# Spreading B's rows over the partitions with TensorE, one load for the small parameters, and new orders, in a fused two-layer kernel

**Profiler page.** One profiled execution on the slowest core, in us unless ns is written; L12 is line 12 of the kernel. 1 busy time (PEld: TensorE's weight loads), 2 busy tenths in 40 slices (PEclk: granted clock), 3 DMA queues, 4 the chain that ended last, 5 costly groups with the idle time before them and its releaser, 6 DMA issues.

```text
span 209.7 us, 3113 instructions; the slowest of 8 cores (203.6 to 209.7 us)
## 1 busy us (share of the span) xinstructions
PE 164.0 (78%) x1014; PEld 123.0 (59%) x1014; DVE 137.5 (66%) x262; ACT 129.0 (61%) x328; POOL 118.3 (56%) x83
## 2 busy tenths in 40 slices
...
GB/s 138 207 183 173 266 225 31 125 148 180 207 148 137 166 124 72 116 383 153 0 3 0 0 6 0 0 3 0 0 3 2 0 3 0 3 2 0 3 0 100
DMA packets 10528, 17.36 MB, mean 83 GB/s; under 512 B 1360, under 2 KB 5136, under 8 KB 10512
## 3 DMA queue, kind: packets, MB, share of 16 engines
...
## 4 chain that ended last, share of the span: by engine, by line
PE 44%; POOL 16%; DVE 9%; issue 8%; ACT 4%; DMA 2%; POOLq 0%; SPq 0%; DVEq 0%; ACTq 0%
PE ps L1025 19%; PE ps L1111 7%; PE ps L1158 5%; POOL hs L482 4%; POOL hs L492 4%; POOL th L492 4%; POOL th L482 3%; PE ps L1183 3%; PE ps L1145 3%; PE ps L1147 2%; PE ps L1146 2%; DMA bs<-bc_rows 2%; DVE hs L482 2%; DVE hs L862 1%; DVE stats L873 1%
## 5 line engine op out<-in xcount | busy, mean ns | idle before, releaser
L1049 PE MATMUL ps<-hs,ident 128*128 128x512 f32 x48 | 31.5, 796 | 16.8 <-POOL hs L492 16.8
L730 ACT ACTIVATE ps<-delta,A_neg 128x255 f32<-128x255 f32 x64 | 27.1, 464 | 12.1 <-DVE hs L862 11.4
L862 DVE TENSOR_TENSOR_SCAN hs<-ps,hs 128x512 f32<-128x512 f32 x24 | 28.4, 1213 | 5.2 <-ACT ps L730 3.4
L1049 PEld LDWEIGHTS ps<-hs,ident 128*128 128x128 f32 x48 | 10.8, 243 | 30.1 <-issue 17.4
L801 ACT ACTIVATE P<-ps,nb 128x128 f32<-128x128 f32 (+1 forms) x64 | 24.4, 416 | 1.5 <-DVE nb L965 1.5
L535 POOL TENSOR_TENSOR Kx<-k_parts,head 128x1024 fp32r<-128x1024 f32 x8 | 15.1, 1891 | 9.3 <-PE ps L1147 8.9
L492 POOL TENSOR_TENSOR hs<-hs,cs 128x1024 f32<-128x1024 f32 x8 | 18.9, 2359 | 0.9 <-POOL hs L492 0.5
L913 DVE SCALAR_TENSOR_TENSOR th<-th,ps 128x256 f32<-128x256 f32 x32 | 13.1, 415 | 7.8 <-ACT gate L759 6.6
L1158 PE MATMUL ps<-ident,P 128*128 128x128 f32 x96 | 13.6, 288 | 2.2 <-ACT P L801 2.2
L965 DVE TENSOR_REDUCE nb<-ps 128x2 f32<-128x384 f32 (+1 forms) x24 | 13.6, 595 | 2.2 <-PE ps L1147 2.0
L677 POOL TENSOR_TENSOR rstd<-var_eps,half_neg 128x2 f32<-128x2 f32 (+1 forms) x10 | 6.4, 650 | 14.9 <-DVE var_eps L885 14.7
...
## 6 DMA issues: line engine op xcount, KB each, us to landing
...
```

The lines of the kernel that those rows point to most:

```text
L730: last = act.activation(dA[g % len(dA)][:, h, 1:], delta[j][:, h, 1:], ACT.Exp, scale=A_neg[:, h, i:i + 1])
L862: dve.tensor_tensor_scan(flat, dA[(j * NS + i) % len(dA)].rearrange("p h t -> p (h t)"), flat, 0.0, ALU.mult, ALU.add).then_inc(scn.sem, 1)
L1049: last = nc.tensor.matmul(bankY[:], ident[:], hs_slots[(j * NP + n) % STATES][:, m] .rearrange("p h t -> p (h t)"), start=n == 0 and m == ...
```

**Starting point.**

| | before |
|---|---|
| time, median of 3 runs | 211.45 us |
| lowest and highest run | 211.0 and 222.82 us |
| profiled execution, its own time | 211.41 us |
| its span on the slowest core (core 0) | 209.7 us |
| spans of the eight cores | 203.6 to 209.7 us |
| PE busy | 164.0 us, 78% |
| DVE busy | 137.5 us, 66% |
| ACT busy | 129.0 us, 61% |
| POOL busy | 118.3 us, 56% |

**Reference program.**

```python
def selective_scan(u, delta, A, B, C, D):
    dA = jnp.exp(delta[..., None] * A[None, None])
    dBu = (delta * u)[..., None] * B[:, :, None, :]
    def step(h, inp):
        dA_t, dBu_t, C_t = inp
        h = dA_t * h + dBu_t
        return (h, jnp.einsum('bdn,bn->bd', h, C_t))
    ...
    return y + u * D[None, None, :]

def L0_attn(x, A_log, D, x_proj_w, dt_proj_w, dt_proj_b):
    x_dbl = jnp.einsum('bld,ed->ble', x, x_proj_w)
    delta_r, B, C = x_dbl[..., :128], x_dbl[..., 128:144], x_dbl[..., 144:]
    delta = softplus(jnp.einsum('blr,dr->bld', delta_r, dt_proj_w) + dt_proj_b)
    return selective_scan(x, delta, -jnp.exp(A_log), B, C, D)

x = layernorm(x + L0_attn(x, ...))                       # stages P and S
x = layernorm(x + ternary_ffn(x, W_up, W_gate, W_down))  # stage A
x = layernorm(x + window_attention(x, w_qkv, w_out))     # stage B
x = layernorm(x + silu_ffn(x, w_gate, w_up, w_down))     # stage C
```

**Modification.** TensorE makes B's two rows on all partitions for the ten units whose `dbu` VectorE does (`spread`: a matmul of one column of the identity, repeated 128 times, with the 32 rows of B and C), into one PSUM bank; VectorE then reads du from SBUF and B from PSUM, and ScalarE's copies of du are gone. The six units whose `dbu` GpSimd does (units 2 and 5 of sequence 0, units 1, 3, 5 and 7 of sequence 1; eight before) still load B, through two slots; C has four. `A_log`, dt's bias and D come in one load instead of three, the first sequence's x is loaded first and the second's last of the first loads, and the negated decay rates are made on ScalarE behind the first softplus steps instead of ahead of everything. The orders of all engines are new: among others sequence 0's `relu` and `delta` and the second weight's `sizes` are now on VectorE, two of the sixteen `prod` (0.S.prod.2 and 1.S.prod.5) are on VectorE, and `S.low` is on GpSimd; the first weight's load stands behind the store of the rows and the first load of C.

```diff
 ORDER_TEXT = {
     "pe": """
-        0.P.xproj@0 0.P.bcproj@1 1.P.bcproj@3 1.P.xproj@1 0.P.dtproj@0 1.P.dtproj@1 0.S.scales.0@1 0.S.sum.0
-        0.S.scales.1@1 0.S.scales.2@0 0.S.sum.1 0.S.sum.2 0.S.sum.3 0.S.sum.4 0.S.sum.5 0.S.sum.6 0.S.sum.7
...
+        0.P.bcproj@3 0.P.xproj@3 0.P.dtproj@1 1.P.xproj@3 1.P.dtproj@3 0.S.spread.0 1.P.bcproj@0
+        0.S.spread.1 0.S.spread.3 0.S.sum.0 0.S.scales.0@0 0.S.sum.1 0.S.spread.4 0.S.sum.2 0.S.spread.6
+        0.S.scales.1@1 0.S.sum.3 0.S.spread.7 0.S.sum.4 0.S.sum.5 1.S.spread.0 0.S.sum.6 0.S.scales.2@1
+        0.S.sum.7 1.S.spread.2 0.A.turn_in@3 1.S.sum.0 1.S.spread.4 0.A.turn.0@3 1.S.sum.1 0.A.ffn.0.0@1
...
     "act": """
-        0.P.bcproj 1.P.bcproj 0.P.xproj 0.P.abs 0.P.relu 0.P.exp 1.P.xproj 0.P.ln 1.P.abs 1.P.relu 0.S.dA.0
-        0.S.du 0.S.dA.1 0.S.dA.2 1.P.exp 0.S.ternary.0 1.P.ln 0.S.dA.3 0.S.dA.4 0.S.dA.5 0.S.dA.6
-        0.S.sizes.1 0.S.sizes.2 0.S.ternary.1 0.S.dA.7 0.S.dA.8 0.S.ternary.2 0.S.dA.9 0.S.dA.10 0.S.dA.11
-        0.S.dA.12 0.S.dA.13 0.S.dA.14 0.S.dA.15 1.S.dA.0 1.S.du 1.S.dA.1 0.S.qkv 1.S.dA.2 1.S.dA.3 1.S.dA.4
...
+        0.P.bcproj 0.P.xproj 0.P.abs 1.P.xproj 0.P.exp 0.P.decay 0.P.ln 1.P.abs 1.P.bcproj 0.S.dA.0 0.S.dA.1
+        1.P.exp 0.S.dA.2 1.P.relu 1.P.ln 0.S.dA.3 0.S.dA.4 0.S.dA.5 0.S.dA.6 0.S.dA.7 0.S.dA.8 0.S.dA.9
+        0.S.ternary.0 0.S.dA.10 0.S.sizes.2 0.S.dA.11 0.S.dA.12 0.S.ternary.1 0.S.dA.13 0.S.dA.14 0.S.dA.15
+        1.S.dA.0 1.S.dA.1 1.S.dA.2 1.S.dA.3 0.S.sum 1.S.dA.4 1.S.dA.5 0.S.ternary.2 0.S.qkv 0.A.turn.0
...
     "dve": """
-        0.S.sizes.0 0.S.scales.0 0.S.dbu.0 0.S.state.0 0.S.state.1 0.S.state.2 0.S.state.3 0.S.scales.1
-        0.S.scales.2 0.S.dbu.2 0.S.state.4 0.S.state.5 0.S.state.6 0.S.state.7 0.S.dbu.4 0.S.state.8
-        0.S.state.9 0.S.state.10 0.S.state.11 0.S.state.12 0.S.state.13 0.S.dbu.7 0.S.state.14 0.S.state.15
...
+        0.P.relu 0.S.delta 0.S.dbu.0 0.S.state.0 0.S.dbu.1 0.S.state.1 0.S.sizes.0 0.S.state.2 0.S.state.3
+        0.S.state.4 0.S.dbu.3 0.S.state.5 0.S.state.6 0.S.scales.0 0.S.prod.2 0.S.dbu.4 0.S.state.7
+        0.S.state.8 0.S.sizes.1 0.S.state.9 0.S.scales.1 0.S.dbu.6 0.S.state.10 0.S.state.11 0.S.dbu.7
+        0.S.state.12 0.S.state.13 0.S.state.14 0.S.state.15 1.S.dbu.0 1.S.state.0 0.S.scales.2 1.S.state.1
+        1.S.state.2 1.S.state.3 0.A.norm.0 1.S.dbu.2 0.A.aggr.0 0.A.eps.0 1.S.state.4 0.A.apply.0
...
     "pool": """
-        0.S.delta 0.S.dbu.1 0.S.prod.0 1.S.delta 0.S.prod.1 0.S.dbu.3 0.S.prod.2 0.S.prod.3 0.S.dbu.5
-        0.S.dbu.6 0.S.prod.4 0.S.prod.5 0.S.prod.6 0.S.prod.7 1.S.dbu.1 1.S.prod.0 1.S.prod.1 0.A.norm.0
-        1.S.dbu.3 1.S.prod.2 1.S.prod.3 1.S.dbu.5 1.S.prod.4 1.S.prod.5 0.A.low.0 1.S.dbu.7 1.S.prod.6
...
+        0.S.prod.0 0.S.dbu.2 0.S.prod.1 1.S.delta 0.S.prod.3 0.S.dbu.5 0.S.prod.4 0.S.prod.5 0.S.prod.6
+        0.S.prod.7 1.S.dbu.1 1.S.prod.0 1.S.prod.1 0.A.norm.0 1.S.dbu.3 1.S.prod.2 1.S.dbu.5 1.S.prod.3
+        0.S.low 1.S.dbu.7 0.A.low.1 1.S.prod.4 0.A.low.2 1.S.prod.6 1.S.prod.7 0.A.norm.1 1.A.norm.0
...
     "sp": """
-        0.S.raw.0 0.P.rows 0.S.raw.1 0.S.B.0 0.S.B.1 0.S.C.0 1.P.rows 0.S.raw.2 0.S.C.1 0.S.B.2 0.S.B.3
...
+        0.P.rows 0.S.C.0 0.S.raw.0 0.S.C.1 1.P.rows 0.S.B.2 0.S.raw.1 0.S.C.2 0.S.C.3 0.S.raw.2 0.S.B.5
...
-BANK_DU = 4
+BANK_B = 4
 BANKS_DA = (5, 6, 7)
-SLOTS = 3
+SLOTS_B, SLOTS_C = 2, 4
 STATES = 4
+B_LOADED = [(j, *n) for j, _, kind, *n in ORDERS["pool"] if kind == "dbu"]
+B_SPREAD = [(j, n) for j in range(2) for n in range(NP) if (j, n) not in B_LOADED]
...
+        par = sb("par", [P, DH * (NS + 2)])
...
-        b_dt = sb("b_dt", [P, DH])
+        b_dt = par[:, DH * NS:DH * NS + DH]
...
-        cs = [sb(f"cs{n}", [P, 2, T]) for n in range(2)] + [gate2[:, 0]]
+        cs = [sb(f"cs{n}", [P, 2, T]) for n in range(2)] + [gate2[:, 0], gate2[:, 1]]
...
-        bs = [at_place("bs0", [P, 2, T], F32, at_x_hi2), bs_odd, gate2[:, 1]]
+        bs = [at_place("bs0", [P, 2, T], F32, at_x_hi2), bs_odd]
...
         dA = [ps[b][:].rearrange("p (h t) -> p h t", h=DH) for b in BANKS_DA]
-        du_ps = ps[BANK_DU][:].rearrange("p (h t) -> p h t", h=DH)
+        b_ps = ps[BANK_B][:].rearrange("p (m t) -> p m t", m=2)
...
@@ -472,25 +476,26 @@
                 bd.wait(eng, j, 2)
                 if j or n:
                     dbu.wait(eng, j, n)
-                eng.wait_ge(b_in[g % SLOTS], 16 * (g // SLOTS + 1))
                 if g >= STATES:
                     ys.wait(eng, (g - STATES) // NP, (g - STATES) % NP + 1)
-                src = du[j][:]
                 if which == "dve":
-                    dup.wait(eng, j, 1)
-                    src = du_ps
-                eng.tensor_tensor(hs_slots[g % STATES], src.unsqueeze(1).broadcast_to([P, 2, DH, T]),
-                                  bs[g % SLOTS][:].unsqueeze(2).broadcast_to([P, 2, DH, T]), ALU.mult
-                                  ).then_inc(dbu.sem, 1)
+                    eng.wait_ge(s_spread, B_SPREAD.index((j, n)) + 1)
+                    rows = b_ps
+                else:
+                    k = B_LOADED.index((j, n))
+                    eng.wait_ge(b_in[k % SLOTS_B], 16 * (k // SLOTS_B + 1))
+                    rows = bs[k % SLOTS_B][:]
+                eng.tensor_tensor(hs_slots[g % STATES], du[j][:].unsqueeze(1).broadcast_to([P, 2, DH, T]),
+                                  rows.unsqueeze(2).broadcast_to([P, 2, DH, T]), ALU.mult).then_inc(dbu.sem, 1)
...
-                eng.wait_ge(c_in[g % SLOTS], 16 * (g // SLOTS + 1))
+                eng.wait_ge(c_in[g % SLOTS_C], 16 * (g // SLOTS_C + 1))
                 if j or n:
                     ch.wait(eng, j, n)
                 eng.tensor_tensor(hs_slots[g % STATES], hs_slots[g % STATES],
-                                  cs[g % SLOTS][:].unsqueeze(2).broadcast_to([P, 2, DH, T]), ALU.mult
...
-            load(w_xp[:], xprojT.rearrange("(k p) e -> p k e", p=P), 0)
-            for j in range(SEQS):
+            def rows_of(j):
                 sp_.dma_start(x_ch[j][:], xT[:, j * T:(j + 1) * T].rearrange("(k p) t -> p k t", p=P)
                               ).then_inc(x_in[j], 16)
+
+            rows_of(0)
+            load(w_xp[:], xprojT.rearrange("(k p) e -> p k e", p=P), 0)
             load(w_dt[:], dtT, 1)
-            load(A_neg[:], A_log.rearrange("(k p) n -> p k n", p=P), 2)
-            load(b_dt[:], dt_b, 2)
-            load(d_one[:], Dskip, 2)
+            load(par[:], params, 2)
+            rows_of(1)
...
                     sp_.wait_ge(s_rows[j], 16)
-                    g = j * NP + n
-                    slot, loaded, used, row = (bs, b_in, dbu, 0) if kind == "B" else (cs, c_in, ch, NS)
-                    if g >= SLOTS:
-                        used.wait(sp_, (g - SLOTS) // NP, (g - SLOTS) % NP + 1)
-                    if kind == "B" and j == 0 and n == 1:
-                        drm.wait(sp_, SEQS - 1, 1)
-                        bcm.wait(sp_, SEQS - 1, 1)
-                    sp_.dma_start(slot[g % SLOTS][:], scratch[j, row + 2 * n:row + 2 * n + 2].partition_broadcast(P)
-                                  ).then_inc(loaded[g % SLOTS], 16)
+                    if kind == "C":
+                        k = j * NP + n
+                        slot, loaded, row = cs[k % SLOTS_C], c_in[k % SLOTS_C], NS
...
+                        k = B_LOADED.index((j, n))
+                        slot, loaded, row = bs[k % SLOTS_B], b_in[k % SLOTS_B], 0
+                        if k >= SLOTS_B:
+                            before, unit = B_LOADED[k - SLOTS_B]
+                            dbu.wait(sp_, before, unit + 1)
+                        if k == 1:
+                            drm.wait(sp_, SEQS - 1, 1)
+                            bcm.wait(sp_, SEQS - 1, 1)
+                    sp_.dma_start(slot[:], scratch[j, row + 2 * n:row + 2 * n + 2].partition_broadcast(P)
...
-            act.wait_ge(s_load[2], 48)
-            act.activation(A_neg[:], A_neg[:], ACT.Exp).then_inc(s_preps, 1)
...
                 if part == ("S", "dA", 0):
-                    act.wait_ge(s_prep, 1)
...
+                elif kind == "decay":
+
+                    act.wait_ge(s_load[2], 16)
+                    act.activation(A_neg[:].rearrange("p h n -> p (h n)"), par[:, 0:DH * NS], ACT.Exp
+                                   ).then_inc(s_preps, 1)
+                    act.wait_ge(s_preps, 1)
+                    act.activation(A_neg[:], A_neg[:], ACT.Copy, scale=-1.0).then_inc(s_preps, 1)
                 elif kind == "abs":
 
                     dtp.wait(act, j, 1)
+                    act.wait_ge(s_load[2], 16)
...
-                elif kind == "du":
-                    bd.wait(act, j, 2)
-                    dbu.wait(act, j - 1, NP)
-                    act.activation(du_ps, du[j][:], ACT.Copy).then_inc(dup.sem, 1)
                 elif kind == "dA":
...
-            dve.wait_ge(s_preps, 1)
-            dve.tensor_scalar(A_neg[:], A_neg[:], -1.0, None, ALU.mult).then_inc(s_prep, 1)
```

(73 more changed lines are left out.)

73 lines of the change are left out of this document (43 added, 30 removed).

**Outcome.** The kernel now needs 8.0% less time.

| | before | after |
|---|---|---|
| time, median (4 runs each) | 211.64 us | 194.72 us |
| lowest and highest run | 211.0 and 222.82 us | 193.87 and 194.86 us |
| ratio after to before | | 0.9201, 95% interval 0.9162 to 0.9241 |
| profiled execution, its own time | 211.41 us | 194.65 us |
| its spans on the eight cores | 203.6 to 209.7 us | 187.5 to 192.9 us |

The change saved 16.9 us. The range given was 196.5 to 207.5 us around 202: the direction was right, the size was not. The run of 222.82 us belongs to a slower state that some executions show, and the ratio leaves such runs out.

The account below looks back on a forecast made before the run. Bounds in turn: a late scan start, ScalarE, then VectorE and GpSimd, with TensorE behind. Gains of 8 and 3 us, less 0 to 2, end the scan 9 to 10 us sooner, mostly reaching the end: 202 us, 196.5 to 207.5.

Parts of the forecast that it names:

- the work behind the scan: After the scan: work nearly the same and TensorE full, so most of the scan's 9 to 10 us reaches the end.
- TensorE's full stretch: Behind the scan, after 94 us: TensorE busy for 33.72 of 34 us, taken as nearly unchanged.
- The first multiplication: Scan's start: one small load, delta on VectorE and no du copy bring it to about 13.5 us, 8 us sooner.
- About 3 us: Between 25 and 36 us: ten decays ahead of the first ternary weight recover 3 of VectorE's 7.6 idle us.
- the sum: Scan's end: 8 us at the start, 3 between 25 and 36, nothing or 1 to 2 lost later; 9 to 10 sooner.
- GpSimd was to shed four products: From 36 to 94 us: four units at 2.36 us go to VectorE at about 1.23; nothing gained or 1 to 2 lost.
- The strongest way to slower: Scan: ten spreads queue behind other TensorE work, each costing VectorE 2 us; 20 us lost, about 222 us; slower 0.05.

**Why the prediction was right about the direction and wrong about the size.**

The main cause of the measured 16.9 us is that sequence 0's feed-forward stage was finished inside the scan, while the scan took 72.2 us in the median of the eight cores, as before (72.3). The time from the scan's last sum to TensorE's first qkv matmul fell from 9.6 to 2.1 us (same median), the largest single term. With TensorE's old order for the down projection put back, and nothing else, that hole was 8.5 us again and the kernel took 204.0 us, 9.7 more (differences are taken from the ratios to the kernel before, run beside each: 0.9659 against 0.9201, times 211.6). The order alone is not enough: with the down projection put ahead of the last sum in the kernel before, the scan became 4.5 us longer and the kernel no faster (211.6 us beside 210.1). The room came from inside the scan, and the spread, by which TensorE makes B's rows instead of a load, makes a large part of it: with B loaded and du copied into PSUM as in the kernel before, but in the new orders, the scan took 79.3 instead of 72.2 us and the kernel 201.4 us, 8.1 more. How much room came from GpSimd, which has four products fewer, no run shows.

Point by point:

- The prediction took the work behind the scan as nearly the same, with TensorE full there. This is the step that failed. It took the end of the scan and the start of TensorE's full stretch for one point. Between them the trace of the kernel before had a chain of the down projection, the residual, the norm and the turn, 9.8 us long on the profiled core (last sum at 96.3, first qkv matmul at 106.1 us), in which TensorE was busy for 5.3 us; the new orders take that chain away, 7.5 us in the median. The full stretch itself shrank as well, from 100.7 to 96.9 us. Both had been counted as unchanged.
- The first multiplication was to fall to about 13.5 us, 8 us sooner. It fell to 13.63 on the slowest core, 8.3 us sooner. But the 21.9 us it was counted from belong to the slowest core alone; the other cores of the kernel before started between 18.8 and 20.4, and in the median the start moved by 5.6 us.
- About 3 us were to come back between 25 and 36 us, where ScalarE held VectorE up with the ternary weights. VectorE's busy time between 25 and 36 us went from 3.37 to 9.56 us, and in the first 14 us of the scan, wherever it starts, from 6.5 to 12.8 (medians), so the place was right and the room larger than said. But the scan did not get shorter by it, as VectorE's work in it grew from 60.3 to 67.3 us, with the products taken from GpSimd and the second weight's sum (2.26 us), while GpSimd's fell from 63.1 to 56.7. The scan ended 5.4 us sooner, not the 9 to 10 of the sum. So a second term was mis-sized, the other way: some 4 us too much were counted up to the scan's end and 11.3 too little behind it, and the total shows only the difference. On the core that ends last the scan even grew by 4.1 us, where the sum had made it 1 to 3 shorter.
- GpSimd was to shed four products, and VectorE to take them at about 1.23 us. The ten products of du and B on VectorE held that price (1.22 us), and so did the two products with C that it took over (1.21 and 1.23). For the ten, that rests on one operand lying in PSUM: with du and B both in SBUF, and B loaded, the same products took 2.05 us in the mean of eight and 1.62 in the mean of two, and that kernel was 8.9 us slower than with du in PSUM. The Trainium skill, page "SBUF — State Buffer", section "SBUF: two separate sides", says that a VectorE operation with two SBUF inputs and a GpSimd operation that reads SBUF exclude each other for a whole instruction. The trace agrees within 0.15 us: such a product that started at 35.10 us, 0.30 us into a GpSimd instruction that ended at 36.06, ended at 37.14 and took 2.04 us, where the wait of 0.96 and the 1.23 us of one with GpSimd idle would make 2.19.
- The strongest way to slower was that each of ten spreads might hold VectorE up by 2 us. VectorE hardly waited for them on the profiled core (groups of instructions: busy us, mean ns of one, idle before):

```profile
L1081 PE MATMUL ps<-o_ch,ident 32*128 32x256 f32 x40 | 14.3, 488 | 2.5 <-DVE hs L488 2.5
L488 DVE TENSOR_TENSOR hs<-du,ps 128x1024 f32<-128x1024 f32 x8 | 9.7, 1216 | 0.9 <-PE ps L1081 0.6
...
L488 DVE TENSOR_TENSOR th<-du,ps 128x1024 f32<-128x1024 f32 x2 | 2.4, 1208 | 1.4 <-PE ps L1081 1.4
```

  The last two lines are VectorE's ten products: of 0.9 + 1.4 = 2.3 us idle ahead of them TensorE ended 0.6 + 1.4 = 2.0. The 40 matmuls of the first line waited 2.5 us, for VectorE.

What the single parts are worth, by undoing each in the changed kernel: the down projection's place 9.7 us, the spread 8.1 us (against loads with du copied into PSUM), the first loads 3.2 us. They add up to 21.0 us, more than the 16.9, so they are not independent of each other. Not isolated is the last term: which of the later orders took 3.8 us out of the full stretch. The clock is a part of it: before, four cores had a mean granted clock of 0.91 or 0.92 in their first 48 us there and took 101.6 to 102.2 us, the other four had 0.97 or 0.98 and took 99.6 to 99.8; after, all eight stood at 1.00 and took 96.9. With the down projection's place alone put back, five cores stood at 0.97 and took 98.1 or 98.2 us. So an estimate for the later orders at about the same clock is 1.5 us (99.7 less 98.2), and for the step from 0.97 to 1.00 another 1.3, which came back with the hole.
